# A four-layer graph network: the step lists of four engines reordered, and seven steps exchanged between GpSimd and VectorE

## The diff under test

The steps are the same, but the lists of TensorE, ScalarE, VectorE and GpSimd have another order. Five steps go from GpSimd to VectorE (`0:bias2`, `3:bias2`, `0:residual3`, `3:residual3`, `3:split3`), and two from VectorE to GpSimd (`3:bias1`, `2:residual3`). The split has another sequence of instructions on VectorE than on GpSimd; the other steps are one instruction on either. In the diff, the middle of the lists of TensorE and ScalarE is cut.

```diff
     tensor="""
-        0:fold_qk 0:fold_values/0 0:rows0 0:fold_values/1 0:fold_qk3 0:fold_bias 1:rows0 0:values/2 0:turn_E0 0:values/0
-        0:values/1 0:values/3 0:spread0/0 2:rows0 1:turn_E0 0:spread0/1 1:values/1 0:spread0/2 1:values/0 0:spread0/3
...
-        2:turn_silu/1 0:spread3/1 1:rows3 0:spread3/0 2:project2 1:values3 3:turn_silu/1 3:turn_silu/0 3:project2
-        2:turn_x3 1:turn_E3 2:rows3 1:spread3/1 0:attend3 3:turn_x3 1:spread3/0 2:turn_E3 3:rows3 0:turn_out3 2:values3
-        2:spread3/1 2:spread3/0 1:attend3 3:turn_E3 3:values3 3:spread3/1 3:spread3/0 1:turn_out3 2:attend3 2:turn_out3
-        3:attend3 3:turn_out3""",
+        0:fold_qk 0:fold_qk3 0:rows0 0:fold_values/0 0:fold_values/1 1:rows0 0:values/2 0:fold_bias 0:values/1
+        0:values/0 0:turn_E0 0:values/3 1:turn_E0 0:spread0/0 0:spread0/1 2:rows0 1:values/0 1:values/1 0:spread0/3
...
+        0:rows3 1:turn_silu/0 2:hidden2/1 1:project2 3:aggregate2 0:values3 0:turn_E3 3:hidden2/1 3:hidden2/0
+        2:turn_silu/0 1:turn_x3 2:turn_silu/1 1:rows3 0:spread3/1 2:project2 3:turn_silu/0 0:spread3/0 3:turn_silu/1
+        3:project2 1:values3 2:turn_x3 1:turn_E3 1:spread3/1 2:rows3 0:attend3 1:spread3/0 3:turn_x3 3:rows3
+        0:turn_out3 2:turn_E3 2:values3 2:spread3/0 2:spread3/1 3:values3 3:turn_E3 1:attend3 3:spread3/0 1:turn_out3
+        3:spread3/1 2:attend3 2:turn_out3 3:attend3 3:turn_out3""",
     scalar="""
-        0:value_weights/0 0:value_weights/1 0:exponentials0 0:values/2 0:columns0 1:exponentials0 0:values/0 0:values/1
...
-        2:columns3 1:edges3/0 3:exponentials3 2:edges3/1 2:values3 2:edges3/0 3:columns3 1:out3_T 3:edges3/0 3:edges3/1
+        0:value_weights/0 0:value_weights/1 0:exponentials0 1:exponentials0 0:values/1 0:values/0 0:values/2 0:columns0
+        0:values/3 0:edges0/0 1:columns0 0:edges0/1 0:edges0/2 1:values/0 1:values/1 0:edges0/3 1:edges0/1 1:values/3
+        1:values/2 2:exponentials0 1:edges0/0 1:edges0/3 2:values/2 1:edges0/2 2:values/0 2:values/1 2:values/3
...
+        1:exponentials3 3:silu_T/1 0:edges3/0 2:x3_T 1:columns3 1:edges3/1 1:values3 2:exponentials3 3:x3_T 0:out3_T
+        1:edges3/0 2:columns3 3:exponentials3 2:edges3/0 2:edges3/1 3:columns3 2:values3 1:out3_T 3:edges3/0 3:edges3/1
         2:out3_T 3:values3 3:out3_T""",
     vector="""
-        0:qk_weights 0:bias_terms 0:logits0 0:qk3_weights 0:bias0 1:logits0 0:bias_parts 2:logits0 0:weights0/0
-        0:weights0/1 3:logits0 0:weights0/2 0:weights0/3 0:head_sum/0 1:weights0/1 0:head_sum/1 1:weights0/0
-        0:head_sum/2 1:weights0/2 1:weights0/3 1:head_sum/0 0:moments/T 1:head_sum/1 2:weights0/0 1:head_sum/2
-        2:weights0/1 2:weights0/3 1:moments/T 2:weights0/2 2:head_sum/0 0:residual1 3:weights0/1 0:moments/C
+        0:qk_weights 0:qk3_weights 0:logits0 0:bias_terms 1:logits0 0:bias0 0:bias_parts 2:logits0 0:weights0/0
+        0:weights0/1 3:logits0 0:weights0/2 0:weights0/3 1:weights0/1 0:head_sum/0 0:head_sum/1 1:weights0/0
+        0:head_sum/2 1:weights0/2 1:weights0/3 1:head_sum/0 0:moments/T 2:weights0/0 1:head_sum/1 1:head_sum/2
+        2:weights0/1 2:weights0/3 1:moments/T 2:weights0/2 2:head_sum/0 0:residual1 0:moments/C 3:weights0/1
         2:head_sum/1 0:norm/C 3:weights0/0 2:head_sum/2 1:residual1 3:weights0/2 1:moments/C 2:moments/T 3:weights0/3
-        0:gate/1 0:gate/0 3:head_sum/0 1:norm/C 3:head_sum/1 0:silu/1 3:head_sum/2 0:silu/0 3:residual0 3:moments/T
-        2:residual1 2:moments/C 1:gate/1 2:norm/C 0:residual2 0:moments/D 1:gate/0 1:silu/1 0:norm/D 3:bias1 1:silu/0
-        2:gate/0 3:residual1 3:moments/C 0:logits3 3:norm/C 2:gate/1 1:residual2 1:moments/D 2:silu/0 2:silu/1 1:norm/D
-        0:split3 3:gate/1 3:gate/0 1:logits3 3:silu/1 3:silu/0 2:residual2 2:moments/D 0:weights3/1 2:norm/D 3:residual2
-        3:moments/D 0:weights3/0 2:logits3 3:norm/D 1:weights3/1 3:logits3 0:normalise3 1:weights3/0 0:moments/F
-        2:weights3/1 0:norm/F 2:weights3/0 1:normalise3 3:weights3/0 3:weights3/1 1:moments/F 2:normalise3 2:residual3
-        1:norm/F 2:moments/F 3:normalise3 2:norm/F 3:moments/F 3:norm/F""",
+        1:norm/C 3:head_sum/0 0:gate/0 0:gate/1 3:head_sum/1 0:silu/1 0:silu/0 3:head_sum/2 0:bias2 3:residual0
+        3:moments/T 2:residual1 1:gate/1 2:moments/C 1:gate/0 2:norm/C 0:residual2 0:moments/D 1:silu/1 0:norm/D
+        1:silu/0 2:gate/0 3:residual1 3:moments/C 0:logits3 3:norm/C 2:gate/1 1:residual2 1:moments/D 2:silu/0 2:silu/1
+        1:norm/D 0:split3 3:gate/1 3:gate/0 1:logits3 3:silu/0 3:silu/1 2:residual2 2:moments/D 0:weights3/1 3:bias2
+        2:norm/D 3:residual2 3:moments/D 0:weights3/0 2:logits3 3:norm/D 1:weights3/1 3:logits3 0:normalise3
+        1:weights3/0 0:residual3 3:split3 0:moments/F 2:weights3/0 2:weights3/1 1:normalise3 3:weights3/0 3:weights3/1
+        1:moments/F 0:norm/F 2:normalise3 1:norm/F 3:normalise3 2:moments/F 3:residual3 3:moments/F 2:norm/F 3:norm/F""",
     gpsimd="""
-        0:own_terms 0:limits 1:own_terms 1:limits 0:split0 1:split0 0:x_terms 1:x_terms 2:limits 3:limits 2:split0
-        0:residual0 0:rsqrt/T 3:split0 0:bias1 1:residual0 2:x_terms 1:rsqrt/T 1:bias1 0:rsqrt/C 2:own_terms 2:residual0
-        0:bias2 3:x_terms 1:rsqrt/C 2:rsqrt/T 0:rms 2:bias1 3:own_terms 1:bias2 3:rsqrt/T 2:rsqrt/C 1:rms 0:rsqrt/D
-        2:bias2 3:rsqrt/C 2:rms 3:bias2 1:rsqrt/D 3:rms 2:rsqrt/D 1:split3 3:rsqrt/D 2:split3 0:residual3 3:split3
-        0:rsqrt/F 1:residual3 1:rsqrt/F 2:rsqrt/F 3:residual3 3:rsqrt/F""",
+        0:own_terms 0:split0 0:limits 1:split0 1:limits 2:limits 3:limits 0:x_terms 1:x_terms 2:split0 0:residual0
+        0:rsqrt/T 3:split0 2:x_terms 1:residual0 0:bias1 1:rsqrt/T 1:own_terms 1:bias1 0:rsqrt/C 3:x_terms 2:residual0
+        1:rsqrt/C 2:rsqrt/T 2:own_terms 2:bias1 0:rms 3:own_terms 3:rsqrt/T 2:rsqrt/C 1:rms 0:rsqrt/D 1:bias2 3:bias1
+        3:rsqrt/C 2:rms 2:bias2 1:rsqrt/D 3:rms 2:rsqrt/D 1:split3 3:rsqrt/D 2:split3 0:rsqrt/F 1:residual3 1:rsqrt/F
+        2:residual3 2:rsqrt/F 3:rsqrt/F""",
```

More of the change, by code:

```diff
@@ L58 @@
     tensor="""
-        0:fold_qk 0:fold_values/0 0:rows0 0:fold_values/1 0:fold_qk3 0:fold_bias 1:rows0 0:values/2 0:turn_E0 0:values/0
-        0:values/1 0:values/3 0:spread0/0 2:rows0 1:turn_E0 0:spread0/1 1:values/1 0:spread0/2 1:values/0 0:spread0/3
-        3:rows0 1:values/3 1:spread0/1 1:values/2 0:attend/0 0:attend/1 1:spread0/0 0:attend/3 0:attend/2 1:spread0/3
-        0:attend/4 1:spread0/2 0:attend/5 2:values/3 2:values/2 2:values/0 2:values/1 1:attend/1 2:spread0/0 2:turn_E0
-        1:attend/0 2:spread0/1 1:attend/3 1:attend/2 1:attend/5 2:spread0/2 1:attend/4 2:spread0/3 3:values/3 3:values/2
@@ L64 @@
[L64 to L68, removed]
@@ L69 @@
-        2:hidden2/1 1:project2 3:aggregate2 0:values3 0:turn_E3 3:hidden2/1 3:hidden2/0 1:turn_x3 2:turn_silu/0
-        2:turn_silu/1 0:spread3/1 1:rows3 0:spread3/0 2:project2 1:values3 3:turn_silu/1 3:turn_silu/0 3:project2
-        2:turn_x3 1:turn_E3 2:rows3 1:spread3/1 0:attend3 3:turn_x3 1:spread3/0 2:turn_E3 3:rows3 0:turn_out3 2:values3
-        2:spread3/1 2:spread3/0 1:attend3 3:turn_E3 3:values3 3:spread3/1 3:spread3/0 1:turn_out3 2:attend3 2:turn_out3
-        3:attend3 3:turn_out3""",
@@ L74 @@
-    scalar="""
-        0:value_weights/0 0:value_weights/1 0:exponentials0 0:values/2 0:columns0 1:exponentials0 0:values/0 0:values/1
[L76 to L84, removed]
-        2:columns3 1:edges3/0 3:exponentials3 2:edges3/1 2:values3 2:edges3/0 3:columns3 1:out3_T 3:edges3/0 3:edges3/1
@@ new lines @@
+        0:fold_qk 0:fold_qk3 0:rows0 0:fold_values/0 0:fold_values/1 1:rows0 0:values/2 0:fold_bias 0:values/1
+        0:values/0 0:turn_E0 0:values/3 1:turn_E0 0:spread0/0 0:spread0/1 2:rows0 1:values/0 1:values/1 0:spread0/3
+        3:rows0 1:spread0/1 0:spread0/2 1:values/3 1:values/2 0:attend/1 0:attend/0 1:spread0/0 0:attend/3 2:values/2
+        0:attend/2 0:attend/4 1:spread0/3 0:attend/5 1:spread0/2 2:values/3 2:values/0 2:values/1 1:attend/1 2:turn_E0
+        1:attend/0 2:spread0/0 2:spread0/1 1:attend/2 1:attend/3 2:spread0/2 1:attend/4 2:spread0/3 1:attend/5
@@ new lines @@
+        3:values/3 0:aggregate1 3:turn_E0 3:values/1 3:values/2 3:values/0 3:spread0/1 0:hidden1 2:attend/1 2:attend/0
+        3:spread0/2 3:spread0/0 0:project1 2:attend/3 3:spread0/3 2:attend/2 1:aggregate1 2:attend/5 1:hidden1
+        2:attend/4 0:aggregate2 1:project1 0:hidden2/1 3:attend/1 3:attend/0 0:hidden2/0 3:attend/3 3:attend/2
+        3:attend/4 2:aggregate1 3:attend/5 1:aggregate2 2:hidden1 0:turn_silu/1 0:turn_silu/0 1:hidden2/1 2:project1
+        1:hidden2/0 0:project2 3:aggregate1 2:aggregate2 3:hidden1 2:hidden2/0 1:turn_silu/1 0:turn_x3 3:project1
@@ new lines @@
+    scalar="""
+        0:value_weights/0 0:value_weights/1 0:exponentials0 1:exponentials0 0:values/1 0:values/0 0:values/2 0:columns0
+        0:values/3 0:edges0/0 1:columns0 0:edges0/1 0:edges0/2 1:values/0 1:values/1 0:edges0/3 1:edges0/1 1:values/3
```

(9 more changed lines are left out.)

## The computation

```python
# layer 0: 8 heads, edge weights from q_i + k_j, masked by adj, slope 0.01
attn = softmax(leaky_relu(q + k.T + (1 - adj) * NEG)); out = sigmoid(concat(attn @ v) @ fp_w + fp_b + x)
# layer 1
out = relu(((1 + eps) * x + adj @ x) @ W1 + b1) @ W2 + b2
# layer 2
out = silu(rmsnorm((eps * x + adj @ x) @ W1 + b1) * w) @ W2 + b2
# layer 3: 4 heads of 32 features, edge weights masked by adj, slope 0.2
out = concat(softmax(where(adj > 0, leaky_relu(e_i + e_j), NEG)) @ h)
```

## Baseline

| | us |
|---|---|
| median of 3 runs (148.1 to 149.63) | 148.22 |
| span of the profiled execution, slowest core (cores: 145.4 to 146.6) | 146.6 |
| VectorE (DVE) busy | 126.6 (86%) |
| TensorE (PE) busy | 118.3 (81%) |
| ScalarE (ACT) busy | 96.3 (66%) |
| GpSimd (POOL) busy | 71.4 (49%) |
| weights, L934 on VectorE, 96 instructions | 46.6, mean 549 ns |
| edges, L677 on ScalarE, 96 instructions | 46.2, mean 594 ns |
| sums over heads, L956 on VectorE, 56 instructions | 15.5, mean 343 ns |
| attention of layer 0, L504 on TensorE, 256 matmuls | 31.0, mean 276 ns |

### Its profile

How to read it: one execution, slowest core, us unless ns; L and a number is a source line. 1 busy time by engine, 2 the same in 40 slices (tenths; PEclk the granted TensorE clock), 3 DMA queues, 4 the chain that set the end, 5 groups by cost and what they waited for, 6 DMA issues and landing times.

```text
span 146.6 us, 2656 instructions; the slowest of 8 cores (145.4 to 146.6 us)
## 1 busy us (share of the span) xinstructions
PE 118.3 (81%) x756; PEld 91.3 (62%) x760; DVE 126.6 (86%) x418; ACT 96.3 (66%) x228; POOL 71.4 (49%) x115
## 2 busy tenths in 40 slices
PE   0769996699999979998999999899967792794810
PEld 0769642289569847997699779685855460562310
DVE  5456699999999999999999997998999969978861
ACT  4002699998949996996406457767989679767000
POOL 1007899927002676512796546256218467810341
PEclk9999999999999999999999999999999689599585
DMA  4699940000000000000000000000000000010012
GB/s 147 149 290 278 286 159 2 0 4 2 0 0 4 0 4 0 0 4 0 0 0 0 4 2 0 2 0 4 0 0 0 0 4 0 2 36 0 9 33 65
DMA packets 4573, 5.47 MB, mean 37 GB/s; under 512 B 336, under 2 KB 3920, under 8 KB 4560
## 3 DMA queue, kind: packets, MB, share of 16 engines
q1 hardware_dynamic: 4560, 5.32, 12.5%
HBM read 4.79 MB, written 0.52 MB: 36 GB/s over the span
## 4 chain that ended last, share of the span: by engine, by line
DVE 58%; PE 11%; ACT 8%; issue 8%; DMA 7%; SPq 3%; POOL 2%; another core or an unknown queue 1%; POOLq 1%; DVEq 0%; ACTq 0%
DVE Wt L934 23%; DVE zsum L956 10%; DMA rows_sb<-row_pack 7%; PE bank L587 7%; ACT Wt L677 5%; DVE x L986 3%; DVE tanh L1010 2%; DVE gate L1003 2%; DVE offset L871 2%; DVE kmax L866 2%; DVE Wt L828 1%; DVE rden L947 1%; DVE b_parts L825 1%; SPq L363 1%; PE bank L598 1%
## 5 line engine op out<-in xcount | busy, mean ns | idle before, releaser
L677 ACT ACTIVATE Wt<-bank,nE,E 128x256 f32<-128x256 f32 x96 | 46.2, 594 | 2.1 <-PE bank L471 2.1
L934 DVE SCALAR_TENSOR_TENSOR Wt<-Wt,E,limit 128x256 f32<-128x256 f32 x96 | 46.6, 549 | 1.1 <-ACT Wt L677 0.9
L504 PE MATMUL bank<-G,Wt 128*128 128x129 f32 x256 | 31.0, 276 | 1.3 <-issue 1.3
L504 PEld LDWEIGHTS bank<-G,Wt 128*128 128x128 f32 x256 | 29.8, 192 | 3.3 <-issue 2.6
L490 PE MATMUL bank<-Wp,xT 128*128 128x512 f32 x32 | 15.7, 602 | 2.1 <-DVE row_RE L874 1.8
L956 DVE SCALAR_TENSOR_TENSOR zsum<-bank,rden,zsum 128x128 f32<-128x128 f32 x56 | 15.5, 343 | 0.3
L587 PE MATMUL bank<-Wt,V 128*64 128x256 f32 x64 | 12.3, 551 | 3.8 <-ACT V L631 3.1
L1078 POOL TENSOR_TENSOR own<-adjT,own_share 128x256 f32<-128x256 f32 x8 | 6.1, 781 | 15.2 <-DMA adjT<-adjT 10.3
L587 PEld LDWEIGHTS bank<-Wt,V 128*64 128x64 f32 x64 | 6.6, 202 | 8.2 <-issue 7.7
L631 ACT COPY G<-bank 128x512 f32<-128x512 f32 x16 | 9.1, 630 | 1.7 <-PE bank L490 1.7
L490 PEld LDWEIGHTS bank<-Wp,xT 128*128 128x128 f32 x32 | 5.4, 190 | 6.5 <-issue 2.6
(11 more groups left out here) (139 smaller groups left out, 256.7 us busy)
## 6 DMA issues: line engine op xcount, KB each, us to landing
adjT<-adjT SPq DMA_DIRECT2D x4, 256.0 KB, 10.2
late_sb<-late SPq DMA_DIRECT2D x1, 833.0 KB, 12.7
rows_sb<-row_pack SPq DMA_DIRECT2D x1, 704.0 KB, 10.6
xT<-xT SPq DMA_DIRECT2D x4, 128.0 KB, 7.8
fpw_sb<-fpw SPq DMA_DIRECT2D x1, 512.0 KB, 7.5
x_in<-x SPq DMA_DIRECT2D x4, 128.0 KB, 11.2
out<-x SPq DMA_DIRECT2D x4, 128.0 KB, 1.8
fold_sb<-fold SPq DMA_DIRECT2D x1, 320.0 KB, 3.8
```

The lines of the kernel that those rows point to most:

```text
L504: mm = pe.matmul(out_bank[:, k:k + GV], Wt[p][:, m, h, n * P:(n + 1) * P], G[p][:, m, h, :], start=m == 0, stop=m == NB - 1)
L677: last = nc.scalar.activation(weight_buffer[s][p][:, m, h, :], bank(g, f"spread{s}", c)[:, k * N:(k + 1) * N], ACT.Relu, scale=E[s][p][:, ...
L934: last = nc.vector.scalar_tensor_tensor(out=w, in0=w, scalar=E[s][p][:, m, 1, h:h + 1], in1=limit[g][:, m, :], op0=ALU.add, op1=ALU.min)
```

## Timing with the edit

Run time went down by 3.6%.

The changed kernel takes 143.45 us (median of 4 runs, 142.96 to 143.92) where the kernel before took 148.32 us in the same comparison: a ratio of 0.9643, with a 95% interval of 0.9599 to 0.9688. It is 4.9 us faster. 145.7 us was predicted, and the range ended at 143.9 us.

A forecast was written before the change was run, and what follows sets the result against it. VectorE was taken to bound the kernel where most of the change acts. The terms 1.6 + 1.0 + 0.3 - 0.4 = 2.5 us took 148.2 to about 145.7 us, range 143.9 to 147.6.

The forecast's parts named there:

- 1.0 us for the split: Tail: graph 3's split goes to VectorE behind graph 1's weights, so attention starts earlier and later spreads don't queue: 1.0 us faster.
- 0.3 us for the last residual: Chain's very end: the last graph's residual takes 0.42 us on VectorE where GpSimd took 0.75 us: 0.3 us faster.
- the clock: Tail: TensorE's clock, granted at 0.79, might fall further; with new waits costing 2 us, the time is 149.8 us.
- The start's term: Start: most of VectorE's idle 0.92 and 1.10 us closes, so the first weights start 1.6 us earlier.
- The middle's term: Full middle: VectorE gets graph 0's second bias sum, about 0.4 us more; graph 3's swapped bias sums cancel.
- The way to the other side: Tail: in-order queues meet new waits costing 2 us and the clock falls: 149.8 us; slower by over 1% given 0.09.

The follow-up runs named there:

- the new start alone: The kernel before with only the new order of the first steps on TensorE, VectorE and GpSimd: 148.66 us, ratio 0.9991.

## Looking back

### Why the prediction's direction was right and its size wrong

**The main cause is the new list of the tail, its order together with the engines of the last residuals.** With the new tail alone (the lists from about 104 us on) behind the old head, the kernel took 145.18 us against 148.69 us: 3.5 of the 4.9 us. Neither part does it alone. The tail's order on the old engines took 147.94 us, and the old order with graph 3's split and last residual on VectorE 146.99 us; the new order with the three exchanged residuals, without the split, took 145.04 us. By the traces the larger part of the gain may be TensorE's granted clock, as said below.

**The tail's terms, 1.0 us for the split and 0.3 us for the last residual, failed, and the clock was counted as a risk only.** The prediction credited the split's move to VectorE. With the split put back on GpSimd the changed kernel took 143.44 us, the same as with it moved (143.45 us). The 0.3 us were not there either:
- *The last residual.* It was priced by its own duration, 0.75 us on GpSimd and 0.42 us on VectorE. But in the kernel before, on six of the eight cores, it began on GpSimd 0.08 us behind its products (the normalised attention, VectorE's L1034, that it adds to x) and ended 0.83 us behind them; in the changed kernel VectorE does other work first, and it ends 0.93 us behind them. What the exchange avoids is a wait that the new order itself makes: with the residual left on GpSimd, graph 2's `rsqrt` stood ahead of it, and it ended 2.39 us behind its products. The stretch from the last weights to the end then took 8.5 us, and 7.0 us with the exchange.

What counted instead, by the traces:
- *The granted TensorE clock.* It rose from 0.79 to 0.91 in the tail. Attentions of 16 matmuls took 3.3 to 3.7 us at the lower of its two levels, 1.2 GHz, and 1.95 us at 2.4 GHz. The Trainium skill, in "TensorE: Matmul & The Clock Gate", section "What's actually happening", says that the gate has only these two levels; the traces agree, with 1.95 and some 3.4 us for the same matmuls. Of the 32 attentions of layer 3 on the eight cores, 19 took over 2.9 us before and 5 in the changed kernel. Products of zeros in the old tail's idle times of TensorE left 2, and the kernel took 146.88 us against 148.53: 1.65 us less. On the six cores where none was left, the time from graph 0's logits of layer 3 to the end fell from 47.8 us to 45.1; with the changed kernel it is 44.2 us (medians). So on a core on which the clock holds it is worth up to 2.7 us in the old order. An attention of 3.42 us in the new order changed nearly nothing, but that was graph 1's, which other work covers; on the three cores of the changed kernel on which graph 0's took 3.4 to 3.6 us the same stretch took 45.2 to 45.3 us, and 44.0 us on the three on which none was slow. On the slowest cores TensorE stood idle for 3.12 us ahead of graph 1's attention before and for 0.06 us in the changed kernel; that this keeps the clock up is likely and was not isolated.
- *The end of the last attention.* Graph 3's ran at half clock on most cores and ended 2.8 us behind the last weights; now it ends 1.1 us behind them (medians). The slowest core before:

```profile
135.22 3.62 PE L587 MATMUL bank<-Wt,V 128*64 128x256 f32 x16
...
140.52 0.42 DVE L1034 TENSOR_TENSOR out<-bank,rden 128x256 f32<-128x256 f32 x1
```

- *ScalarE's wait.* Between graph 2's edges and graph 3's it lost 3.10 us before, and 0.71 us with the new tail. TensorE now turns and projects graph 3 ahead of graph 1's attention, so a slow attention no longer holds these edges up. Moving these two steps alone took 147.29 us, 0.9% faster, with graph 3's attention at 1.95 us on every core.
- *What GpSimd does beside VectorE's weights.* Graph 1's four weights took 2.96 us beside graph 0's residual and the split, 2.08 us beside the split's begin alone, and 1.66 us beside neither. The prediction saw the 2.96 us and blamed the split alone; the 2.08 us cost nothing in the kernel's time.

How these share the tail's 3.5 us in the new order was not run.

**The start's term, 1.6 us, came near in the trace and failed in the sum.** It rested on VectorE being full behind the start, so that an earlier entry would move all that follows. The first weights started 1.2 us earlier in the median of the cores. But the new start alone took 148.66 us against 148.53 us; of its lead of 1.5 us, 0.7 us was left at the 21st of 96 weights. The whole new head (the lists ahead of the tail) with the old tail took 149.54 us, 0.6% slower. There the median core gained 1.2 us and the slowest lost 1.0 us, at a mean granted clock of 0.906 to 0.928, and the time is that of the slowest. With the new tail the same head is worth 1.7 us (145.18 to 143.45 us). The addition itself failed: 3.5 us for the tail and -0.9 us for the head give 2.6 us, and together they gave 4.9 us.

**The middle's term, 0.4 us slower, had the wrong sign.** VectorE did get the extra bias sum, but the stretch from the first weights to graph 0's logits of layer 3 fell from 70.2 to 69.3 us. With the new head alone it took 69.2 us and with the new start alone 70.9 us, so the gain is that of the head's order behind the start and its exchanged bias sums; which of them brings it was not run. The 96 weights took 42.3 us in all in place of 46.6 us; the likeliest reading is that GpSimd works beside them at other moments.

**The way to the other side did not come about.** Putting TensorE's steps of graph 3 ahead of graph 1's attention, and the split ahead of graph 2's weights, was to cost 2 us and the clock. The first gave time back, the second changed nothing, and the clock rose. So the direction was right in part by luck: two of the steps that were to bring the gain brought none, and one that was counted as a danger brought some.

### What to carry to other kernels

Price a step that moves between in-order queues by what stands in front of it and what runs beside it, not by its duration on either engine. Give the granted clock of a stretch a term of its own, and not only a place among the risks. A saving ahead of a stretch whose length is not fixed is not a term of a sum: measure the stretch behind it with and without, in a two-by-two of heads and tails. Where the time is that of the slowest core, read the spread over the cores, since a gain of the median core can be lost there.

### What was not expected of the hardware

VectorE and GpSimd slow each other, in both directions. Graph 1's four weights took from 1.66 to 2.96 us, by how much GpSimd ran beside them. The converse in the kernel before, GpSimd's timeline:

```profile
25.81 3.87 POOL L1067 TENSOR_SCALAR limit<-adjT 128x512 bf16<-128x512 f32 x1
29.84 0.62 POOL L1067 TENSOR_SCALAR limit<-adjT 128x512 bf16<-128x512 f32 x1 [0.15 <-POOL limit L1067]
```

Two instructions of the same form: one took 3.87 us while VectorE ran eight weights from 25.96 to 29.21 us, the other 0.62 us after them. The Trainium skill, in "GPSIMD Engine Reference", section "Specifications", says that GpSimd shares its SBUF interfaces with VectorE and contends with instructions that read two SBUF inputs. The weights read two, and the traces agree.

Which side loses can differ between cores that run the same lists. In the changed kernel, on core 1 and then on core 2:

```profile
24.76 3.25 DVE L934 SCALAR_TENSOR_TENSOR Wt<-Wt,E,limit 128x256 f32<-128x256 f32 x8
24.74 3.85 POOL L1091 TENSOR_TENSOR x_bias<-x_in,bias 128x256 f32<-128x256 f32 x1
...
26.01 0.88 POOL L1091 TENSOR_TENSOR x_bias<-x_in,bias 128x256 f32<-128x256 f32 x1
```

On five cores one GpSimd instruction took 3.85 to 3.99 us and the first eight weights 3.25 us, the same as before; on the other three GpSimd's instructions took 0.57 to 0.89 us each and the eight weights 4.60 to 4.96 us. Those three cores have the longest spans, 140.7 to 141.2 us against 139.6 to 140.5.
